# Node stage of a graph and mixture-of-experts layer: row stores split into partitions 0 to 111 and 112 to 124

## Chip, core and metric

One core of one Trainium2 chip runs the whole layer as one program. The metric is the device time of one execution in microseconds (us). The kernel before takes 2685.78 us, the median of 2 runs (2685.64 to 2685.93).

## What is computed

6250 nodes with 256 features, 100,000 edges sorted by destination. Cut to what matters here:

```python
xn = layernorm(x)
# graph branch
q, k, v = xn @ Wq + bq, xn @ Wk + bk, xn @ Wv + bv      # 4 heads of 64
alpha = sum(q[dst] * k[src]) / 8                        # per edge and head
out = segment_softmax_sum(alpha, v[src], dst) + xn @ Wskip + bskip
h = layernorm(xn + out) ; gnn = layernorm(h + gelu(h @ W1 + b1) @ W2 + b2)
# mixing branch: 8 heads of 32, softmax of q over features, of k over nodes
q, k, v = split(xn @ Wqkv)
mix = layernorm((softmax(q) * 32 ** -0.5) @ (softmax(k, nodes).T @ v) @ Wout)
x = x + gnn + mix
x = x + moe(layernorm(x))                               # 8 experts, best 2, gelu
```

## The kernel before

The program is a sequence of stages with a barrier between them: constants, node stage, step tables, edge stage (about 490 to 1740 us), dense stage, expert stage and combine stage. All vectors are kept in tiles of 125 nodes, one node a partition, so that 50 tiles cover the 6250 nodes; every buffer in SBUF has 125 partitions.

The node stage (`node_phase`) is the one that is changed. It goes over the 50 tiles in 25 groups of two (`group_bodies`: three groups written out, a loop with four groups a turn, and the rest written out). For each tile:

- SyncE loads x for a group, two groups ahead (line 291: 250 KB as two runs of 1 KB for each of 125 partitions), into one of two buffers.
- VectorE takes the statistics (332) and normalises (346), GpSimd the reciprocal root (455, 457) and the sum of the normalised row and a bias (464).
- TensorE turns the normalised tile (587), ScalarE keeps the turned copy (526), and TensorE makes three products of 512 columns in fp32 (597): `pqk` (query and key), `pvs` (value and skip), `pmqk` (query and key of the mixing branch). Each has one PSUM buffer, freed by the engine that reads it.
- VectorE reads them out: the query sum `qf` (363), the key and the value into `kv` (365, 369), the skip row into `s1` (374), the maxima and the shifted mix query `eq` (380, 385, 388); ScalarE keeps the mix key (559), takes the exponential of `eq` (561) and keeps a copy of the normalised row (563); VectorE sums it (352, 356), and GpSimd multiplies into `qm` (484).
- The query is cut into three bf16 parts, over several tiles of delay: ScalarE 535, GpSimd 472, ScalarE 541, GpSimd 479. The parts are kept in eight buffers `qp`.
- Four stores to HBM for each tile: SyncE issues `kv` (line 313, 125 rows of 2064 bytes) and `s1` (314, rows of 1024 bytes) of the tile once both are complete, and then `qm` (296, rows of 1024 bytes) of the tile before; ScalarE issues the query parts (547, rows of 1536 bytes) of the tile six before. `kv`, `s1` and `qm` have two buffers each. The engine that refills a buffer waits for the store out of it: VectorE at 365 for `kv` and at 374 for `s1`, GpSimd at 484 for `qm`, ScalarE at 535 for `qp`. A completed transfer adds 16 to its buffer's semaphore.

All engines work through their instructions in the order written, so an engine that waits also delays what stands behind it: behind the `qm` product on GpSimd are the parts of the query, behind those (through their buffers) VectorE's `qf` and ScalarE's parts.

After the tile loop comes the key softmax of the mixing branch: TensorE, VectorE make the maximum over all nodes (616 to 624, 414 to 419), and then VectorE shifts (424), ScalarE exponentiates (575) and TensorE adds up (632) tile by tile. ScalarE issues the last six query stores before its first exponential. The step tables follow, which load the query parts back.

Two later stages already move rows in parts of 112 and 13 partitions: the load of the query parts in `step_tables` (809), and the combine stage with its loads of the experts' outputs (2120) and the stores of the result (2143).

Of the kernel before, what the change touches and what calls it, by code (L numbers as in the profile page):

```python
# [27 lines left out]
P = 125  # L28
NT = N // P
# [12 lines left out]
GU = 4  # L42
CAP = N + P
ETILES = 2 * N // P + NE
SPARE = NE
TU = 6
TW = D + 2
JUNK = (NE + SPARE) * 2 * P
GC = 4
# [26 lines left out]
def ds(start, size):  # L76
    return bass.ds(start, size)


def wait(eng, sem, value):  # L80

    if isinstance(value, int) and value <= 0:
        return
    eng.wait_ge(sem, value)  # L84
# [105 lines left out]
def node_phase(nc, c, used, x, w, kv_d, s1_d, qm_d, q_d):  # L190


    with ExitStack() as ctx:
# [20 lines left out]
        kv = sb("kv", [P, 2, ROW])  # L214
        s1 = sb("s1", [P, 2, D])
        qf = sb("qf", [P, GU, D])
        qr = sb("qr", [P, GU, D])
        qp = sb("qp", [P, 2 * GU, QP, D], BF16)
        eq = sb("eq", [P, 2, D])
        qm = sb("qm", [P, 2, D])  # L220
# [35 lines left out]
        s_qo = [sem(f"q_out{b}") for b in range(2 * GU)]  # L256
# [8 lines left out]
        s_kvo = [sem(f"kv_out{b}") for b in range(2)]  # L265
        s_s1o = [sem(f"s1_out{b}") for b in range(2)]
        s_qmo = [sem(f"qm_out{b}") for b in range(2)]
# [19 lines left out]
        @block.sync  # L287
        def _(sp):
            def load(g):
                wait(sp, s_xn, 2 * (g.i - 1))  # L290
                sp.dma_start(xt[:, g.b, :, :],
                             x[ds(g.i * (2 * P), 2 * P), :].rearrange("(t p) d -> p t d", p=P)).then_inc(s_x[g.b], 16)

            def store_qm(n, b):
                sp.wait_ge(s_qm, n + 1)
                sp.dma_start(qm_d[ds(n * P, P), :], qm[:, b, :]).then_inc(s_qmo[b], 16)

            load(Group(0, 0))
            for k, name in enumerate(("Wq", "Wk")):
                sp.dma_start(wg[:, :, k * D:(k + 1) * D],  # L300
                             w["L0_gnn_" + name].rearrange("(c p) n -> p c n", p=128)).then_inc(s_w[0], 16)
            sp.dma_start(wm[:, :, :], w["L0_mix_Wqkv"].rearrange("(c p) n -> p c n", p=128)).then_inc(s_w[2], 16)
            sp.dma_start(wo[:, :, :], w["L0_mix_Wout"].rearrange("(c p) n -> p c n", p=128)).then_inc(s_w[3], 16)
            load(Group(0, 1))

            def body(g):
                if g.within(0, NGR - 2):
                    load(g.plus(2))
                for j in range(2):
                    n = 2 * g.i + j  # L310
                    sp.wait_ge(s_qk, n + 1)
                    sp.wait_ge(s_vs, n + 1)
                    sp.dma_start(kv_d[ds(n * P, P), :], kv[:, j, :]).then_inc(s_kvo[j], 16)
                    sp.dma_start(s1_d[ds(n * P, P), :], s1[:, j, :]).then_inc(s_s1o[j], 16)
                    if j or g.within(1, NGR):
                        store_qm(n - 1, 1 - j)

            group_bodies(sp, body)
            store_qm(NT - 1, 1)
            for s in (s_kvo, s_s1o, s_qmo):  # L320
                for b in range(2):
                    sp.wait_ge(s[b], 16 * (NT // 2))
            for b in range(2 * GU):
                sp.wait_ge(s_qo[b], 16 * ((NT + 2 * GU - 1 - b) // (2 * GU)))

        @block.vector
        def _(dve):
# [30 lines left out]
            def tile(g, j):  # L358
                n = 2 * g.i + j

                dve.wait_ge(s_g[0], n + 1)
                wait(dve, s_rest, n - GU + 1)
                dve.tensor_tensor(qf[:, Lagged(g, j, 0).half, :], pqk[0:P, 0:D], bias[:, 0, :], ALU.add).then_inc(s_qf, 1)
                wait(dve, s_kvo[j], 16 * g.i)
                dve.tensor_tensor(kv[:, j, 0:D], pqk[0:P, D:2 * D], bias[:, 1, :], ALU.add).then_inc(s_qk, 1)
                if j or g.within(1, NGR):
                    mixq_sum(n - 1, 1 - j)
                dve.wait_ge(s_g[1], n + 1)
                dve.tensor_tensor(kv[:, j, D:ROW].rearrange("p (h v) -> p h v", h=H)[:, :, 0:HD],
                                  pvs[0:P, 0:D].rearrange("p (h v) -> p h v", h=H),  # L370
                                  bias[:, 2, :].rearrange("p (h v) -> p h v", h=H), ALU.add)
                dve.wait_ge(s_xnb, n + 1)
                wait(dve, s_s1o[j], 16 * g.i)
                dve.tensor_tensor(s1[:, j, :], pvs[0:P, D:2 * D], xnb[:, j, :], ALU.add).then_inc(s_vs, 1)
                if j == 0 and g.within(0, NGR - 1):
                    variance(g.plus(1))

                dve.wait_ge(s_g[2], n + 1)
                q3 = pmqk[0:P, 0:D].rearrange("p (h d) -> p h d", h=MH)
                dve.tensor_reduce(hm[:, 0, :], q3, AX, ALU.max).then_inc(s_sm, 1)  # L380
                if j == 0 and not g.within(1, NGR):
                    dve.tensor_copy(rmax[:, :], pmqk[0:P, D:2 * D]).then_inc(s_rm, 1)
                else:
                    dve.wait_ge(s_rm, n)
                    dve.tensor_tensor(rmax[:, :], rmax[:, :], pmqk[0:P, D:2 * D], ALU.max).then_inc(s_rm, 1)
                dve.wait_ge(s_sm, 2 * n + 1)
                wait(dve, s_qm, n - 1)
                dve.tensor_tensor(eq[:, j, :].rearrange("p (h d) -> p h d", h=MH), q3,
                                  hm[:, 0, :].unsqueeze(2).broadcast_to([P, MH, MD]), ALU.subtract).then_inc(s_eqr, 1)
                if j == 0 and g.within(0, NGR - 1):  # L390
                    normalise(g.plus(1))
# [54 lines left out]
        def _(pool):  # L446
# [33 lines left out]

            def mixq(n, j, turn):
                pool.wait_ge(s_rs, n + 1)
                wait(pool, s_qmo[j], 16 * turn)
                pool.tensor_tensor(qm[:, j, :].rearrange("p (h d) -> p h d", h=MH),  # L484
                                   eq[:, j, :].rearrange("p (h d) -> p h d", h=MH),
                                   hm[:, 2, :].unsqueeze(2).broadcast_to([P, MH, MD]), ALU.mult).then_inc(s_qm, 1)
# [24 lines left out]
        def _(act):  # L511
# [17 lines left out]
            def q_high(g, j):  # L529

                t = Lagged(g, j, 1)
                if t.there():
                    act.wait_ge(s_qf, t.n + 1)
                    wait(act, s_qo[t.pos], 16 * t.turn)
                    act.activation(qp[:, t.pos, 0, :], qf[:, t.half, :], ACT.Copy).then_inc(s_hi, 1)

            def q_middle(g, j):
# [5 lines left out]
            def store_q(g, j):  # L543
                t = Lagged(g, j, 6)
                if t.there():
                    act.wait_ge(s_lo, t.n + 1)
                    act.dma_start(q_d[ds(t.n * P, P), :], qp[:, t.pos, :, :].rearrange("p a d -> p (a d)")
                                  ).then_inc(s_qo[t.pos], 16)

            def body(g):  # L550
                for j in range(2):
# [182 lines left out]
def step_tables(nc, c, used, st, src, dst, q_d):  # L734


    with ExitStack() as ctx:
# [65 lines left out]
        @block.scalar  # L803
        def _(act):
            act.wait_ge(s_in, 16 * (4 * (GC + 1) + 1))
            q_rows = q_d.rearrange("(g t p) d -> g p t d", t=NT // QL, p=P)
            for g in range(QL):
                for lo, hi in ((0, 112), (112, P)):
                    act.dma_start(c.slots[lo:hi, 1 + g * (NT // QL):1 + (g + 1) * (NT // QL), :].bitcast(BF16),
                                  q_rows[g, lo:hi, :, :]).then_inc(st.q_in[min(g, 1)], 16)  # L810

# [478 lines left out]
class Routed:  # L1290
# [3 lines left out]
    def __init__(self, ctx, nc):  # L1294
# [8 lines left out]
        self.zeros = sb("zeros", [P, D + 1])  # L1303
        self.junk = sb("junk", [P, NE + SPARE])
        self.loaded = ctx.enter_context(nc.semaphore("x_weights_in"))

        self.tok_d = nc.dram_tensor("token_rows", (NE * CAP + SPARE * P, TW), F32, kind="Internal").ap()
        self.y_d = nc.dram_tensor("expert_rows", (2 * N + JUNK, D), F32, kind="Internal").ap()


def dense_phase(nc, c, xp, w, s1_d, qm_d):
# [6 lines left out]
    with ExitStack() as ctx:  # L1318
# [65 lines left out]
        def _(sp):  # L1384
# [30 lines left out]
            with nc.allow_non_contiguous_dma("one element of each spare row"):  # L1415
                for k in range(SPARE):
                    rows_k = ds(NE * CAP + k * P, P)
                    sp.dma_start(xp.tok_d[rows_k, 0:D + 1], xp.zeros[:, :]).then_inc(s_spare, 16)
                    sp.dma_start(xp.tok_d[rows_k, D + 1:TW], xp.junk[:, NE + k:NE + k + 1]).then_inc(s_spare, 16)
            sp.wait_ge(s_spare, 16 * 2 * SPARE)  # L1420

        @block.gpsimd
        def _(pool):
# [8 lines left out]
                      allow_small_or_imprecise_dtypes=True).then_inc(S["set"], 1)  # L1432
            pool.iota(xp.junk[:, :], pattern=[[2 * P, NE + SPARE]], base=2 * N, channel_multiplier=2,
                      allow_small_or_imprecise_dtypes=True).then_inc(S["set"], 1)
# [660 lines left out]
def combine_phase(nc, c, xp, out):  # L2095


    RC = 4
    PARTS = ((0, 112), (112, P))
    with ExitStack() as ctx:  # L2100
        def sb(name, shape, dt=F32):
            return ctx.enter_context(nc.sbuf_tensor("f_" + name, shape, dt))
# [91 lines left out]
```

## Time and profile before

| | before |
|---|---|
| device time, median of 2 runs | 2685.78 us |
| device time of the profiled execution | 2680.45 us |
| its span, first to last instruction | 2678.4 us |
| mean granted TensorE clock | 0.938 |
| TensorE busy | 2057.7 us (77%) |
| VectorE busy | 2008.4 us (75%) |
| ScalarE busy | 1326.4 us (50%) |
| GpSimd busy | 1483.6 us (55%) |
| moved by DMA | 410.08 MB, mean 153 GB/s |

The shares are means over stages with different limits, so the stage has to be read by itself. Times inside the trace count from the start of the span. The DMA share of a window is the mean busy share of the core's 16 DMA engines, and the granted clock 1.00 is 2.4 GHz, 0.50 is 1.2 GHz. In the tables of issues KB is 1024 bytes.

### The profile page before, as it was taken

Reading aid. Unit: us, or ns where it says so; the run is one execution under the profiler, and the core shown is the slowest. Engines: PE = TensorE matmul, PEld = TensorE weight load, DVE = VectorE, ACT = ScalarE, POOL = GpSimd, SP = SyncE. Lnnn points to the kernel's source line nnn. Section 1 sums busy time; section 2 is a strip of 40 time slices with the busy share of each in tenths; the row PEclk is TensorE's granted clock in tenths of the full one; section 3 lists DMA queues with packets and bytes.
Section 4 is the critical chain, followed back from the end, with each engine's and each line's share of the span. In section 5 each row is a group of like instructions: output and inputs, shape, how many; then the busy total and the mean of one; then the engine's idle time right before and its main releaser. Section 6 shows DMA issues by size and latency. Waiting matters only on the chain. (4 is left out here: it accounts for less than half of the span.)

```text
span 2678.4 us, 53474 instructions
## 1 busy us (share of the span) xinstructions
PE 2057.7 (77%) x9860; PEld 1372.8 (51%) x9861; DVE 2008.4 (75%) x6135; ACT 1326.4 (50%) x4876; POOL 1483.6 (55%) x1664
## 2 busy tenths in 40 slices
PE   8888875577777777777777777748999998498880
PEld 3333343254444444444444444437888886366660
DVE  5555533499999999999999999936888887344446
ACT  2222230077777777777777777833443443122220
POOL 3444410577676767667676677415776777244440
PEclk9999987699999999999999999979999999699995
DMA  3333314877777777777777777442222222233339
GB/s 125 122 122 120 120 55 112 216 229 218 216 210 209 220 204 222 202 208 218 207 221 205 208 220 219 139 141 74 74 67 69 68 68 63 67 98 91 101 87 291
DMA packets 225012, 410.08 MB, mean 153 GB/s; under 512 B 50696, under 2 KB 135148, under 8 KB 224800
## 3 DMA queue, kind: packets, MB, share of 16 engines
q0 software_dynamic: 97024, 259.51, 34.1%
q1 hardware_dynamic: 105802, 121.41, 14.7%
q10 hardware_dynamic: 21974, 27.16, 3.6%
q14 instruction: 180, 1.47, 0.2%
q8 instruction: 32, 0.52, 0.1%
HBM read 336.59 MB, written 70.71 MB: 152 GB/s over the span
## 5 line engine op out<-in xcount | busy, mean ns | idle before, releaser
L992 POOL DMA_INDIRECT e_kv<-kv_rows,e_idx x880 | 860.4, 978 | 370.9 <-issue 225.7
L1149 ACT ACTIVATE e_wv<-e_kv,e_ex 128x65 f32<-128x65 f32 x3520 | 859.0, 338 | 25.9 <-issue 22.4
L1218 PE MATMUL e_pa<-e_wv,e_oh 128*125 128x260 f32 x1760 | 498.5, 406 | 22.7 <-ACT e_wv L1149 10.6
L1207 PE MATMUL e_pq<-slots,e_ohT 125*128 x2640 | 401.5, 285 | 65.7 <-DVE e_ohT L1018 56.4
L1207 PEld LDWEIGHTS e_pq<-slots,e_ohT 125*128 125x128 bf16 x2640 | 229.9, 99 | 272.7 <-issue 220.7
L1218 PEld LDWEIGHTS e_pa<-e_wv,e_oh 128*125 128x125 f32 x1760 | 299.4, 190 | 90.6 <-ACT e_wv L1149 22.7
L1026 DVE TENSOR_TENSOR e_prod<-e_pq,e_kv 128x512 f32<-128x512 f32 x440 | 295.3, 671 | 53.1 <-issue 30.1
L1032 DVE TENSOR_REDUCE e_score<-e_prod 128x8 f32<-128x512 f32 x440 | 298.7, 679 | 4.8 <-issue 0.6
L1917 POOL DMA_INDIRECT expert_rows<-m_y,m_dest x108 | 127.5, 1180 | 189.7 <-DVE m_y L1999 182.0
L1047 DVE SCALAR_TENSOR_TENSOR slots<-slots,e_keep,e_pa 125x260 f32 x440 | 209.3, 476 | 13.3 <-PE e_pa L1218 7.2
L1771 PE MATMUL d_pffn<-d_W,d_fT 128*125 128x256 f32 x800 | 188.1, 384 | 0.0
L1010 DVE TENSOR_TENSOR e_oh<-iota,e_row 128x250 f32<-128x250 f32 x440 | 178.0, 405 | 3.4 <-issue 2.8
L1797 PE MATMUL d_ph<-d_hT,d_W 128*128 128x250 f32 x800 | 173.1, 374 | 0.0
L1771 PEld LDWEIGHTS d_pffn<-d_W,d_fT 128*125 128x125 f32 x800 | 148.0, 190 | 20.5
L1797 PEld LDWEIGHTS d_ph<-d_hT,d_W 128*128 128x128 f32 x800 | 142.4, 189 | 26.9
L1170 ACT ACTIVATE e_seg<-e_seg 68x128 f32<-68x128 f32 x55 | 17.0, 309 | 271.7 <-DVE e_seg L1093 271.7
L1452 POOL DMA_INDIRECT token_rows<-d_tok,d_idx x100 | 126.3, 1263 | 28.9 <-issue 25.7
L1727 ACT ACTIVATE d_fT<-d_ph,d_bf 128x250 f32<-128x250 f32 x200 | 93.8, 469 | 89.4 <-PE d_ph L1797 89.4
L484 POOL TENSOR_TENSOR n_qm<-n_eq,n_hm 125x256 f32<-125x256 f32 x50 | 30.8, 615 | 182.6 <-DMA mixq_rows<-n_qm 168.1
L1018 DVE TENSOR_SCALAR e_ohT<-e_rb,lane 125x256 bf16<-125x256 bf16 x440 | 125.4, 285 | 7.3 <-DMA e_rb<-step_rows 7.3
L597 PE MATMUL n_pmqk<-n_wm,n_xnT 128*125 128x512 f32 x200 | 103.0, 640 | 35.1 <-ACT n_kmix L559 35.1
L2033 ACT ACTIVATE m_hid<-m_hid 125x256 f32<-125x256 f32 x108 | 45.0, 417 | 169.3 <-DVE m_hid L1986 169.3
(289 smaller groups left out, 3421.9 us busy)
## 6 DMA issues: line engine op xcount, KB each, us to landing
e_rb<-step_rows SPq DMA_DIRECT2D x110, 256.0 KB
e_kv<-kv_rows,e_idx POOLq DMA_INDIRECT x880, 4.1
m_tk<-token_rows SPq DMA_DIRECT2D x108, 126.0 KB
kv_rows<-n_kv SPq DMA_DIRECT2D x50, 252.0 KB
f_ya<-expert_rows SPq DMA_DIRECT2D x25, 448.0 KB
query_parts<-n_qp ACTq DMA_DIRECT2D x50, 187.5 KB
slots<-query_parts ACTq DMA_DIRECT2D x5, 1680.0 KB
n_xt<-in_x_dram SPq DMA_DIRECT2D x25, 250.0 KB
```

The costliest lines, as they stand in the source:

```text
L992: pool.indirect_dma_start(out=kv[:, r, j, :], out_offset=None, in_=kv_d[:, :], in_offset=bass.IndirectOffsetOnAxis(ap=idx[:, k.ring, 2 * s ...
L1010: dve.tensor_tensor(oh[:, s % OR, :, :], c.iota[0:EP, 0:P].unsqueeze(1).broadcast_to([EP, 2, P]), st.row[:, ds((k.c * SPC + s) * 2, 2)].un ...
L1026: dve.tensor_tensor(prod[:, :, :], pq[s % 2][0:EP, :].rearrange("p (j d) -> p j d", j=2), kv[:, k.place(s, KVR), :, 0:D], ALU.mult).then_i ...
L1032: dve.tensor_reduce(score[:, k.ring, :, 2 * s:2 * s + 2].rearrange("p h j -> p j h"), prod[:, :, :].rearrange("p j (h d) -> p j h d", h=H) ...
L1047: dve.scalar_tensor_tensor(slot, slot, st.keep[:, ds(q, 1)], pa[s % 2][0:P, 0:SLOT], ALU.mult, ALU.add).then_inc(S["added"], 1)
L1149: m = act.activation(w4[:, j, h, :], kv[:, k.place(s, KVR), j, D + h * VH:D + (h + 1) * VH], ACT.Copy, scale=ex[:, k.ring, h, 2 * s + j:2 ...
L1207: m = pe.matmul(pq[s % 2][0:EP, j * D:(j + 1) * D], ohT[:, s % OR, j, :], c.slots[:, ds(n + 1, 1), part * D // 2:(part + 1) * D // 2] .rea ...
L1218: m = pe.matmul(pa[s % 2][0:P, 0:SLOT], oh[:, s % OR, j, :], wv[:, k.place(s, WR), j, :], start=j == 0, stop=j == 1)
L1452: pool.indirect_dma_start(out=xp.tok_d[:, :], out_offset=bass.IndirectOffsetOnAxis(ap=idx[:, m.q, 2 * k + t:2 * k + t + 1], axis=0), in_=t ...
L1771: x = pe.matmul(pffn[0:P, t * D:(t + 1) * D], fT[:, f, t * P:(t + 1) * P], W2[:, f, :], start=f == 0, stop=f == NF - 1)
L1797: x = pe.matmul(ph[f % 2][:, 0:2 * P], W1[:, cc, f * 128:(f + 1) * 128], hT[:, cc, :], start=cc == 0, stop=cc == KC - 1)
L1917: pool.indirect_dma_start(out=xp.y_d[:, :], out_offset=bass.IndirectOffsetOnAxis(ap=dest[:, t.place(TU):t.place(TU) + 1], axis=0), in_=y[: ...
```

## The change

Each of the four stores of a tile is issued as two transfers, one of partitions 0 to 111 and one of partitions 112 to 124. Both add 16 to the same semaphore, so every wait for a store counts in 32. The loads of x and all other stages are unchanged; `PARTS`, which the combine stage had of its own, now stands at the top of the file, and `step_tables` uses it by name.

```diff
+PARTS = ((0, 112), (112, P))
@@ node_phase, SyncE
             def store_qm(n, b):
                 sp.wait_ge(s_qm, n + 1)
-                sp.dma_start(qm_d[ds(n * P, P), :], qm[:, b, :]).then_inc(s_qmo[b], 16)
+                for lo, hi in PARTS:
+                    sp.dma_start(qm_d[ds(n * P + lo, hi - lo), :], qm[lo:hi, b, :]).then_inc(s_qmo[b], 16)
...
                     sp.wait_ge(s_qk, n + 1)
                     sp.wait_ge(s_vs, n + 1)
-                    sp.dma_start(kv_d[ds(n * P, P), :], kv[:, j, :]).then_inc(s_kvo[j], 16)
-                    sp.dma_start(s1_d[ds(n * P, P), :], s1[:, j, :]).then_inc(s_s1o[j], 16)
+                    for lo, hi in PARTS:
+                        sp.dma_start(kv_d[ds(n * P + lo, hi - lo), :], kv[lo:hi, j, :]).then_inc(s_kvo[j], 16)
+                    for lo, hi in PARTS:
+                        sp.dma_start(s1_d[ds(n * P + lo, hi - lo), :], s1[lo:hi, j, :]).then_inc(s_s1o[j], 16)
...
-                    sp.wait_ge(s[b], 16 * (NT // 2))
+                    sp.wait_ge(s[b], 32 * (NT // 2))
...
-                sp.wait_ge(s_qo[b], 16 * ((NT + 2 * GU - 1 - b) // (2 * GU)))
+                sp.wait_ge(s_qo[b], 32 * ((NT + 2 * GU - 1 - b) // (2 * GU)))
@@ node_phase, VectorE
-                wait(dve, s_kvo[j], 16 * g.i)
+                wait(dve, s_kvo[j], 32 * g.i)
...
-                wait(dve, s_s1o[j], 16 * g.i)
+                wait(dve, s_s1o[j], 32 * g.i)
@@ node_phase, GpSimd
-                wait(pool, s_qmo[j], 16 * turn)
+                wait(pool, s_qmo[j], 32 * turn)
@@ node_phase, ScalarE
-                    wait(act, s_qo[t.pos], 16 * t.turn)
+                    wait(act, s_qo[t.pos], 32 * t.turn)
...
                     act.wait_ge(s_lo, t.n + 1)
-                    act.dma_start(q_d[ds(t.n * P, P), :], qp[:, t.pos, :, :].rearrange("p a d -> p (a d)")
-                                  ).then_inc(s_qo[t.pos], 16)
+                    for lo, hi in PARTS:
+                        act.dma_start(q_d[ds(t.n * P + lo, hi - lo), :], qp[lo:hi, t.pos, :, :].rearrange("p a d -> p (a d)")
+                                      ).then_inc(s_qo[t.pos], 16)
```

## Rows read from the trace of the kernel before

**Rows 1.** The page's first line: span and instructions.

```profile
span 2678.4 us, 53474 instructions
```

**Rows 2.** Windows: us, busy by engine (instructions), PE clock, DMA share, GB/s.

```profile
24.00:61.30 37.30, 37.30 (x99) 16.78 (x98) 27.04 (x87) 14.09 (x43) 18.07 (x30) 1.00 0.33 112
61.30:343.10 281.80, 240.73 (x575) 101.27 (x574) 155.64 (x509) 81.10 (x248) 120.40 (x202) 0.96 0.33 121
2620.00:2660.00 40.00, 0.00 (x0) 0.00 (x0) 31.30 (x72) 0.00 (x0) 0.00 (x0) 0.50 1.05 334
```

**Rows 3.** Waits, 100 to 340 us: who waited for whom, total, times, longest.

```profile
POOL n_qm L484 <- DMA mixq_rows<-n_qm: 139.0, 35, 5.4
...
DVE n_qf L363 <- POOL n_qr L472: 41.9, 18, 2.4
...
DVE n_kv L365 <- DMA kv_rows<-n_kv: 22.6, 20, 1.4
```

**Rows 4.** Timeline of VectorE, q sums 3, 9 and 50: start, us.

```profile
28.98 0.42 DVE L363 TENSOR_TENSOR n_qf<-n_pqk,n_bias 125x256 f32<-125x256 f32 x1 [0.63 <-PE n_pqk L597]
...
61.28 0.42 DVE L363 TENSOR_TENSOR n_qf<-n_pqk,n_bias 125x256 f32<-125x256 f32 x1 [0.72 <-POOL n_qr L472]
...
343.11 0.42 DVE L363 TENSOR_TENSOR n_qf<-n_pqk,n_bias 125x256 f32<-125x256 f32 x1 [0.63 <-PE n_pqk L597]
```

**Rows 5.** The page's DMA issues of the node stage, KB each.

```profile
kv_rows<-n_kv SPq DMA_DIRECT2D x50, 252.0 KB
...
query_parts<-n_qp ACTq DMA_DIRECT2D x50, 187.5 KB
...
n_xt<-in_x_dram SPq DMA_DIRECT2D x25, 250.0 KB
skip_rows<-n_s SPq DMA_DIRECT2D x50, 125.0 KB
mixq_rows<-n_qm SPq DMA_DIRECT2D x50, 125.0 KB
```

**Rows 6.** Timeline of TensorE, one tile from pmqk to pmqk.

```profile
46.82 1.88 PE L597 MATMUL n_pmqk<-n_wm,n_xnT 128*125 128x512 f32 x4
...
52.19 1.02 PE L597 MATMUL n_pmqk<-n_wm,n_xnT 128*125 128x512 f32 x2
```

**Rows 7.** Timeline of SyncE's queue, all issues of one pair of tiles.

```profile
189.09 3.83 SPq L313 DMA_DIRECT2D kv_rows<-n_kv  x1
193.10 0.26 SPq L314 DMA_DIRECT2D skip_rows<-n_s  x1
193.57 2.26 SPq L296 DMA_DIRECT2D mixq_rows<-n_qm  x1
196.33 0.45 SPq L313 DMA_DIRECT2D kv_rows<-n_kv  x1
196.97 1.08 SPq L314 DMA_DIRECT2D skip_rows<-n_s  x1
198.14 0.62 SPq L296 DMA_DIRECT2D mixq_rows<-n_qm  x1
199.04 2.53 SPq L291 DMA_DIRECT2D n_xt<-in_x_dram  x1
```

**Rows 8.** Combine stage's load issues: ns min/median/max, first and last start.

```profile
L2120 SPq DMA_DIRECT2D f_ya<-expert_rows x50: 309/382/544, 2616.2 to 2667.2; - x50
```

**Rows 9.** Query stores' issues on ScalarE, columns as in rows 8.

```profile
L547 ACTq DMA_DIRECT2D query_parts<-n_qp x50: 268/269/2382, 53.3 to 356.9; - x50
```

**Rows 10.** Timelines at the end of the tile loop, VectorE, GpSimd and ScalarE.

```profile
347.21 0.42 DVE L388 TENSOR_TENSOR n_eq<-n_pmqk,n_hm 125x256 f32<-125x256 f32 x1
...
352.00 0.61 POOL L484 TENSOR_TENSOR n_qm<-n_eq,n_hm 125x256 f32<-125x256 f32 x1 [1.54 <-DMA mixq_rows<-n_qm]
...
355.27 1.47 POOL L479 TENSOR_TENSOR n_qp<-n_qr,n_qp 125x256 bf16<-125x256 f32 x2
...
359.35 0.72 ACT L575 ACTIVATE n_ek<-n_ek 125x256 f32<-125x256 f32 x2 [3.60 <-issue]
```

More of the change, by code:

```diff
@@ L807, in _ @@
             for g in range(QL):
-                for lo, hi in ((0, 112), (112, P)):
+                for lo, hi in PARTS:
                     act.dma_start(c.slots[lo:hi, 1 + g * (NT // QL):1 + (g + 1) * (NT // QL), :].bitcast(BF16),
@@ L2098, in combine_phase @@
     RC = 4
-    PARTS = ((0, 112), (112, P))
     with ExitStack() as ctx:
```

## The prediction, made before the change was run

> **What bounds the kernel now.** I read the page first, for the size of the stage that is changed: the profiled execution took 2680.45 us, 2678.4 of them its span [rows 1], and the node stage is the first part of it, 50 tiles of 125 rows. Then the windows of that stage. From 24 to 61.3 us TensorE is busy all the time at a granted clock of 1.00; from 61.3 to 343.1 us it is busy 240.73 of 281.8 us, though its work for a tile is the same. The DMA share is 0.33 in both [rows 2]. That number is the key. In the window 2620 to 2660 us, in which the combine stage moves its rows in transfers of 112 and 13 partitions, the share reaches 1.05 at 334 GB/s [rows 2], so all 16 DMA engines can be full. 0.33 / 1.05 x 16 = 5.0: in the node stage five engines are full and eleven idle, for over 300 us. Its rate then stands at 121 GB/s, 24.2 GB/s for each of the five.
>
> The waits of 100 to 340 us say whom it hurts: GpSimd waits 139.0 us in total for the landing of a mix-query store, VectorE's q sum 41.9 us for GpSimd's rest behind that, and VectorE's key copy 22.6 us for the landing of a key/value store [rows 3]. All three are one cause, a buffer that is still being stored.
>
> The starts of the q sum (line 363) give the period. The third is at 28.98, the ninth at 61.28 and the last, the fiftieth, at 343.11 us [rows 4]: (61.28 - 28.98) / 6 = 5.38 us a tile before the backlog bites, (343.11 - 61.28) / 41 = 6.87 us after. Both have an explanation of their own. A tile moves 252 + 187.5 + 125 + 125 KB of stores and half of a 250 KB load [rows 5], 814.5 KB or 834 kB; at 121 GB/s that is 6.89 us, the slow period. TensorE from one pmqk product to the next takes 52.19 - 46.82 = 5.37 us without a gap [rows 6], the fast one. In the fast part the demand is 834 kB / 5.38 us = 155 GB/s against 112 served [rows 2], so the backlog grows until the double buffers are full; that is why the good pace ends at the ninth tile.
>
> **The change part by part.** Each of the four stores of 125 rows becomes one of 112 and one of 13; semaphore counts are doubled to match. The loads of x stay as they are, as does every other stage: the list of parts only moves to the top of the file.
>
> *Transfers.* I take it that 112 rows go over 16 engines with 7 rows each and 13 rows over 13 engines, since the same two shapes filled all engines in the combine stage [rows 2]. A row of all four stores is 689.5 / 125 = 5.52 KB. A low-numbered engine then gets 8 rows, 44.1 KB, and a fifth of the load, 25 KB: 70.8 kB a tile. At 24.2 GB/s that is 2.93 us, at the combine stage's 334 / 16 = 20.9 GB/s it is 3.39 us. Either is under 5.37, so the engines stop being the bound and no backlog forms.
>
> The Trainium skill's page "DMA: Bandwidth & Descriptors", in "Why a DMA increments its semaphore by 16 and not by 1", states that a transfer uses the largest count up to 16 that divides the outer dimension of both sides: 5 for 125, 16 for 112, 13 for 13. By that rule the sum is the one just made, and it agrees with the 5.0 of the windows.
>
> *The new floor.* With no buffer late, TensorE is next. It was fully busy at clock 1.00 for 37 us [rows 2], and everything around it kept up then: VectorE 27.04, ScalarE 14.09, GpSimd 18.07 busy of 37.3. So the remaining 41 intervals shrink from 6.87 to 5.38 us: 281.83 - 41 x 5.38 = 61.2 us saved.
>
> *Issues on SyncE.* A pair of tiles had 6 stores and 1 load, and has 12 and 1. The combine stage's issues of just these shapes take 0.38 us (median, 0.54 at most) [rows 8]: 13 x 0.38 = 4.9 us a pair, at most 7.0, against 10.76. Hidden under TensorE. Queued behind a later issue on SyncE are the store of the mix query and the load of x two groups ahead; both have a tile's time or more to spare. SyncE takes some 6 x 0.38 = 2.3 us until a tile's stores are all out, and a buffer is used again two tiles, 10.8 us, later.
>
> *Issues on ScalarE.* One more of 0.27 us a tile [rows 9]. ScalarE is busy 14.09 of 37.3 us in the fast part [rows 2], so it costs nothing there. In the drain of the last six query stores it is on the path: some 0.3 us behind the last one.
>
> *The end of the tile loop.* After the last tile the key softmax pass can't begin until ScalarE has drained the query stores. VectorE's last shift is at 347.21; GpSimd's last mix query starts only at 352.00, having waited for a store to land; its last two query parts start at 355.27 and take 1.47; ScalarE's first exponential of the pass comes at 359.35, after 3.60 us of issuing [rows 10]. Without late stores the shift ends at 347.63, two ScalarE and two VectorE operations (0.4, 0.4, 0.4, 0.2 us) bring the mix query to about 349.1, the same 4.74 us of GpSimd work end at 353.8, and with two issues ScalarE is free at 354.4. That is 4.9 us less. The pass itself, the tables and all later stages start earlier and are otherwise untouched.
>
> *Sum.* 61.2 + 4.9 = 66.1 us off the profiled 2680.45, so 2614. The median of the runs shown is 5.3 us above the profiled execution, and the difference carries over: 2685.8 - 66 = 2620 us.
>
> **Rivals.** *No spreading* (0.07). The HBM side of these stores is one contiguous block, unlike that of the combine stage, whose transfers have two runs a partition; if the split over engines goes by that, or if five engines is a property of the queue in this stage, the two transfers share the same five engines. Nothing gets faster, 13 issues are hidden in 13.7 us, and the time stays at 2686. For it: no row shows a contiguous store on 16 engines. Against: the count of 5 fits the 125 partitions.
> The Trainium skill's page "DMA: Bandwidth & Descriptors" has a rule that speaks against the change, in "Rules for kernel authors": two transfers to separate groups of partitions aren't worth it, since both go over the same engines. By it the time stays at 2686, as just said. Its ground is that one transfer already uses all 16; the share of 0.33 [rows 2] says that here it doesn't.
>
> *Partial spreading* (0.07). The 13 rows go to one engine, or a chain in the tile that the backlog hid gives a period between the two. With 13 + 7 = 20 rows on one engine it gets 110.3 + 25 KB = 138.6 kB, 5.73 us a tile: 0.35 x 41 = 14 us are lost again, 2634 us. Against the first: in the combine stage such an engine would carry (13 + 7) / 125 of 334 GB/s, 53 GB/s, over twice the 24.2 that an engine reaches here.
>
> *SyncE becomes the bound* (0.04, the one on the other side). In the backlog the pair of tiles at 189 us spent 3.83, 0.26, 2.26, 0.45, 1.08 and 0.62 us on its stores and 2.53 on the load [rows 7]. If that is the cost of writing a transfer's descriptors and not a full queue's push-back, doubling the stores gives 2 x 8.50 + 2.53 = 19.5 us a pair, 9.77 a tile, 2.9 more than now: + 119 us over 41 tiles, about 2805 us. It decides from 13.74 / 13 = 1.06 us an issue; from 10.76 / 13 = 0.83 us on it eats into the gain. Against it: the same kinds of issue span 0.26 to 3.83 us in one pair, which the push-back explains and the size doesn't, and the combine stage never went over 0.54 [rows 8].
>
> *The clock* is no case of its own. If the granted clock stays at the mean of 0.96 [rows 2], some of the stage being at the lower level, the period is 5.38 / 0.96 = 5.60 and 9 us are lost, 2629. It fell in the stretch in which TensorE stood idle between tiles and not in the one in which it was busy throughout, so I expect 1.00.
>
> **How the numbers follow.** The forecast has 0.82, with 2612 to 2631 as its own range: below, the floor of TensorE allows no more than 61.2, the end of the loop perhaps 2 us more, and runs differ by a few us; above, the clock. To leave out less than 2 in 10 the range reaches to the partial case, 2634. A measurement of this kernel can tell about 2% from no change, 53.7 us, so faster means under 2632: the forecast and part of the partial case, 0.85. Within 2% are no spreading and the rest of the partial one, 0.11. Slower is SyncE, 0.04.
>
> **What the new profile would show.** Right: starts of the q sum 5.4 us apart to the last, (28.98 + 47 x 5.38 = 282 us instead of 343.11); the DMA share of the stage falling below 0.33 while its rate rises to about 155 GB/s; no waits on the landing of the three kinds of stores; SyncE issues of 0.3 to 0.5 us; the first exponential of the key pass 11 us after the last q sum, not 16. Wrong: a share still at 0.33 (no spreading), SyncE issues above 0.83 us (SyncE), a period between 5.4 and 6.9 us with TensorE waiting for ScalarE or VectorE (a hidden chain), or a gain given back behind 420 us, in stages that I take as unchanged.

## The result and the profile after

The changed kernel takes 2616.24 us (median of 2 runs, 2614.08 and 2618.41); the ratio to the kernel before is 0.9741, with a 95% interval of 0.9699 to 0.9783. The forecast was 2620 with a range of 2612 to 2634. The profiled execution took 2614.08 us, 66.4 less than that of before; the sum had given 66.1.

The page's first line, and the windows of the node stage (columns as in [rows 2]):

```profile
span 2612.0 us, 53974 instructions
...
24.00:61.30 37.30, 37.30 (x99) 16.78 (x98) 27.06 (x86) 13.55 (x40) 17.78 (x31) 1.00 0.41 122
61.30:282.00 220.70, 220.70 (x577) 99.51 (x576) 159.42 (x510) 84.56 (x250) 122.07 (x203) 1.00 0.51 155
```

TensorE is busy all of the tile loop at a granted clock of 1.00, and DMA moves 155 GB/s where it moved 121 [rows 2]. The q sums number 3, 9 and 50 in VectorE's timeline, to be set against [rows 4]:

```profile
29.41 0.42 DVE L367 TENSOR_TENSOR n_qf<-n_pqk,n_bias 125x256 f32<-125x256 f32 x1 [0.63 <-PE n_pqk L602]
...
61.71 0.42 DVE L367 TENSOR_TENSOR n_qf<-n_pqk,n_bias 125x256 f32<-125x256 f32 x1 [0.72 <-POOL n_qr L476]
...
281.69 0.42 DVE L367 TENSOR_TENSOR n_qf<-n_pqk,n_bias 125x256 f32<-125x256 f32 x1 [0.63 <-PE n_pqk L602]
```

The last 41 intervals take (281.69 - 61.71) / 41 = 5.37 us each, TensorE's own time for a tile [rows 6]. The longest waits of 100 to 280 us (columns as in [rows 3]):

```profile
POOL n_qm L488 <- DVE n_hm L360: 66.9, 34, 2.5
ACT n_xnT L530 <- PE n_pT L592: 43.2, 34, 1.5
ACT n_kmix L564 <- DVE n_eq L392: 39.9, 29, 1.9
```

No engine waits for the landing of a store any more; GpSimd waits for VectorE, as its order of work has it. SyncE, which now has waits for work (its own waits in the same stretch, and the issues of one pair of tiles in its timeline, against [rows 7]; "x2" merges the two parts of a store and the gap between them):

```profile
SPq L314 <- DVE n_s L378: 65.1, 34, 2.9
```

```profile
101.89 0.82 SPq L316 DMA_DIRECT2D kv_rows<-n_kv  x2
102.91 0.82 SPq L318 DMA_DIRECT2D skip_rows<-n_s  x2
103.82 0.76 SPq L298 DMA_DIRECT2D mixq_rows<-n_qm  x2
104.86 0.30 SPq L292 DMA_DIRECT2D n_xt<-in_x_dram  x1
107.26 0.82 SPq L316 DMA_DIRECT2D kv_rows<-n_kv  x2
108.28 0.82 SPq L318 DMA_DIRECT2D skip_rows<-n_s  x2
109.31 0.83 SPq L298 DMA_DIRECT2D mixq_rows<-n_qm  x2
```

The end of the tile loop, GpSimd and ScalarE, against [rows 10]:

```profile
287.70 0.62 POOL L488 TENSOR_TENSOR n_qm<-n_eq,n_hm 125x256 f32<-125x256 f32 x1 [1.49 <-DVE n_hm L360]
...
290.78 1.67 POOL L483 TENSOR_TENSOR n_qp<-n_qr,n_qp 125x256 bf16<-125x256 f32 x2
...
290.87 3.30 ACTq L552 DMA_DIRECT2D query_parts<-n_qp  x8
294.22 0.72 ACT L580 ACTIVATE n_ek<-n_ek 125x256 f32<-125x256 f32 x2 [2.94 <-issue]
```

Where the time went, from the starts in the two traces: the last q sum comes 343.11 - 281.69 = 61.4 us earlier, the first exponential of the key pass 359.35 - 294.22 = 65.1 us earlier, and the span is 66.4 us shorter. All but about 1 us of the gain is made in the node stage, and nothing of it is given back behind it.

How many engines a transfer really uses can be counted. The DMA packets under 512 bytes of 100 to 280 us are all 4 bytes long in both traces, and they are read here as marks of completion, one for each engine of a transfer. The packets of this stretch, before and after:

```profile
DMA packets 16912, 21.83 MB, mean 121 GB/s; under 512 B 588, under 2 KB 13593, under 8 KB 16912
```

```profile
DMA packets 24403, 27.46 MB, mean 153 GB/s; under 512 B 3955, under 2 KB 20262, under 8 KB 24401
```

180 us are 26.2 tiles before and 33.5 after. With 5 engines for each of four stores and for the load of two tiles, 4 x 5 + 2.5 = 22.5 a tile, 590 are due before, and there are 588. With 16 + 13 for each store it is 4 x 29 + 2.5 = 118.5 a tile, 3970, and there are 3955. By the rule in the Trainium skill's page "DMA: Bandwidth & Descriptors", in "Why a DMA increments its semaphore by 16 and not by 1", a transfer of 125 rows uses 5 engines, one of 112 rows 16 and one of 13 rows 13, and each engine in use marks its end by itself. Both counts agree with it.

### The profile page after: what moved, and what is told of

It is laid out like the page before. It is cut to its first block and busy times, and to the rows that moved or that the text cites. A ratio compares the mean times of both kernels' runs of the same rounds, so it can differ in the third digit from the quotient of the medians.

```text
span 2612.0 us, 53974 instructions
## 1 busy us (share of the span) xinstructions
PE 2037.0 (78%) x9860; PEld 1366.1 (52%) x9861; DVE 2012.2 (77%) x6135; ACT 1329.5 (51%) x4876; POOL 1487.1 (57%) x1664
## 5 line engine op out<-in xcount | busy, mean ns | idle before, releaser
L1154 ACT ACTIVATE e_wv<-e_kv,e_ex 128x65 f32<-128x65 f32 x3520 | 859.0, 337 | 28.1 <-issue 16.2
L1223 PEld LDWEIGHTS e_pa<-e_wv,e_oh 128*125 128x125 f32 x1760 | 298.8, 189 | 91.1 <-ACT e_wv L1154 22.5
L1991 DVE TENSOR_TENSOR m_hid<-m_pu,x_be 125x256 f32<-125x256 f32 x108 | 45.9, 425 | 106.3 <-PE m_pt L2060 40.6
L2069 PE MATMUL m_pu<-x_We,m_tkT 128*125 x432 | 118.7, 397 | 0.5 <-issue 0.5
```

What stands on the lines that cost most here:

```text
L1154: m = act.activation(w4[:, j, h, :], kv[:, k.place(s, KVR), j, D + h * VH:D + (h + 1) * VH], ACT.Copy, scale=ex[:, k.ring, h, 2 * s + j:2 ...
L1223: m = pe.matmul(pa[s % 2][0:P, 0:SLOT], oh[:, s % OR, j, :], wv[:, k.place(s, WR), j, :], start=j == 0, stop=j == 1)
```

## The experiments

The theory: the stage runs at the pace of the fullest of three things, namely TensorE (5.37 us a tile), the busiest DMA engine (its bytes at 24.2 GB/s), and SyncE's issues. The rivals: two transfers for each store help by themselves, wherever they are cut; only the store that is waited for counts; each transfer more costs its share. Each kernel is compared with the kernel before, run beside it.

### The same two transfers, cut where they don't spread

```diff
+CUT = ((0, 115), (115, P))
-for lo, hi in PARTS:          # at the four stores
+for lo, hi in CUT:
```

> The same number of transfers and bytes as in the change, but split at partition 115 (115 and 10 rows) in place of 112. Theory (what counts is how many DMA engines a shape of rows is spread over, here 5 for 115 and 10 for 10): a low-numbered engine gets 23 + 1 rows of 5.52 KB and 25 KB of load, 161.2 kB a tile, at 24.2 GB/s 6.66 us; the tile period goes back to 6.6 to 6.7 us from the ninth tile on, the stage waits for stores again, and the time is about 2616 + 41 x 1.28 + 4 = 2672 us (2660 to 2682). The issues on SyncE become long again, over 0.6 us on the mean. Rival (two transfers in flight for each store are what helps, wherever the cut is): 2616 us, period 5.37.

Measured: 2677.48 us, ratio 0.9973 (0.9962 to 0.9985). The window, two waits and the packets of 100 to 280 us:

```profile
100.00:280.00 180.00, 149.87 (x365) 64.80 (x366) 99.96 (x330) 53.39 (x162) 79.16 (x133) 0.97 0.38 124
...
POOL n_qm L489 <- DMA mixq_rows<-n_qm: 98.5, 26, 5.0
...
DVE n_kv L370 <- DMA kv_rows<-n_kv: 17.0, 15, 1.7
...
DMA packets 18340, 22.28 MB, mean 124 GB/s; under 512 B 1666, under 2 KB 14946, under 8 KB 18339
```

Moving the cut by three partitions takes back seven eighths of the gain. The rate of 124 GB/s is 834 / 124 = 6.73 us a tile (6.66 expected; 834 kB is what a tile moves), and the waits for landings are back. That is the change undone in its effect with all its transfers still there, so the number of transfers isn't what helps.

### A cut that spreads half as well

```diff
+CUT = ((0, 100), (100, P))
-for lo, hi in PARTS:          # at the four stores
+for lo, hi in CUT:
```

> Split at partition 100 (100 and 25 rows: 10 and 5 engines). Theory (there is a threshold, the 5.37 us of TensorE): a low-numbered engine gets 10 + 5 rows of 5.52 KB and 25 KB of load, 110.4 kB a tile, at 24.2 GB/s 4.56 us, still under 5.37, so the time is that of the change, 2616 us (2612 to 2622), period 5.37, with no wait for a store. Rival (every step of spreading gives its share, since latency and not the rate of the busiest engine counts): between 2616 and 2672, near 2635.

Measured: 2620.50 us, ratio 0.9757 (0.9737 to 0.9778). Window and packets of the same stretch:

```profile
100.00:280.00 180.00, 180.00 (x471) 81.19 (x470) 129.16 (x414) 68.28 (x201) 101.27 (x168) 1.00 0.50 154
...
DMA packets 22773, 27.74 MB, mean 154 GB/s; under 512 B 2106, under 2 KB 18576, under 8 KB 22771
```

TensorE is never idle. The last q sum stands 261.0 us behind the first, against 261.1 in the change. This kernel and the one before it have the same number of engines in a store, 10 + 5 and 5 + 10: 62.5 completions a tile, 2106 in 33.5 tiles here, 1666 in some 26.7 tiles there. What differs is the rows of the busiest engine, 15 against 24. So it is the busiest engine's load, and below a threshold it costs nothing: the 4.56 us worked out for it are under 5.37.

### The key/value store alone

```diff
+WHOLE = ((0, P),)
-for lo, hi in PARTS:          # at skip, mix-query and query-part stores,
+for lo, hi in WHOLE:          # whose waits count in 16 again
```

> Only the key/value store is split at 112, the three other stores stay one transfer of 125 rows. Theory (load of the busiest engine): 8 rows of 2064 bytes, 25 rows of 3584 bytes and 25 KB are 131.7 kB, at 24.2 GB/s 5.44 us, just over TensorE's 5.37: a slow backlog, 2616 + 41 x 0.07 = 2619 us (2615 to 2626). Rival (each store's own late landing counts, and the mix-query store was the one most waited for): GpSimd goes on waiting for the mix-query store in most tiles and the gain is half or less, 2650 us or more.

Measured: 2624.13 us (2615.87 to 2629.07), ratio 0.9783 (0.9766 to 0.9801). Window and longest wait of 100 to 280 us:

```profile
100.00:280.00 180.00, 178.98 (x465) 80.26 (x464) 125.08 (x411) 66.60 (x198) 99.62 (x167) 1.00 0.45 153
...
POOL n_qm L489 <- DMA mixq_rows<-n_qm: 73.7, 30, 3.7
```

GpSimd still waits for the mix-query store, 73.7 us in total, and yet TensorE is idle for only 1 us in 180: a wait that is long and costs next to nothing. From first to last q sum it is 263.1 us, 2 more than in the change, and the last 41 intervals take 5.42 us each, 5.44 expected. One transfer more for each tile brings nearly all of the gain, since it takes 17 of 25 rows of 2064 bytes off the busiest engine. The rival, that the store most waited for must be the one to be split, is wrong.

### The load alone

```diff
+for lo, hi in PARTS:          # the four stores are whole, as before
+    sp.dma_start(xt[lo:hi, g.b, :, :], rows[lo:hi, :, :]).then_inc(s_x[g.b], 16)
```

> The four stores whole, as in the kernel before; only the load of x is split at partition 112. Theory (bytes of the busiest engine, whichever way they go): 25 rows of 5.52 KB and 8 rows of 1 KB are 149.4 kB, 6.17 us a tile at 24.2 GB/s, so 0.70 us a tile less than before from about the ninth tile on: 2686 - 41 x 0.70 = 2657 us (2648 to 2668), still with waits for the stores. Rival (only the stores matter, since only they are waited for; the loads are never late): 2686 us.

Measured: 2656.59 us, ratio 0.9884 (0.9865 to 0.9902). The same window and its packets:

```profile
100.00:280.00 180.00, 158.29 (x405) 70.17 (x404) 109.82 (x362) 57.16 (x173) 84.40 (x143) 1.00 0.38 134
...
DMA packets 18998, 24.08 MB, mean 134 GB/s; under 512 B 991, under 2 KB 15415, under 8 KB 18998
```

834 / 134 = 6.22 us a tile, 6.17 expected, and 2657 us was the time worked out. No engine but VectorE once, at the start, ever waited for a load, and still splitting the loads takes 28 us off the stage (294.9 us from first to last q sum against 322.6): bytes on a full engine cost the same whoever waits for them. The busiest engine's bytes thus fit at five points: 166.8 kB, from which the rate of 24.2 GB/s was taken, 161.2, 149.4 and 131.7 kB, whose times it gave within 2%, and 110.4 kB, which is under the floor.

### The load as well, and the query store whole

```diff
+for lo, hi in PARTS:          # on top of the change
+    sp.dma_start(xt[lo:hi, g.b, :, :], rows[lo:hi, :, :]).then_inc(s_x[g.b], 16)
```

> The load of x split too, on top of the change. Theory (TensorE is the bound, DMA is hidden): nothing, 2616 us (2610 to 2624), last query sum 261 us after the first, as in the change; the share of the stage still about 0.5. Rival (the load is the last transfer on five engines and still costs the stage something): 2 us or more less between the first and the last query sum.

```diff
-for lo, hi in PARTS:          # the change, with the query-part store in one again
+for lo, hi in WHOLE:
     act.dma_start(q_d[ds(t.n * P + lo, hi - lo), :], ...)
```

> SyncE's three stores split, the query store whole. Theory (TensorE is the bound and the busiest engine has room): 8 rows of 4112 bytes, 25 rows of 1536 and 25 KB are 96.9 kB, 4.0 us at 24.2 GB/s, so the period stays 5.37; ScalarE's drain at the end of the loop issues 4 stores in a row in place of 8, so the first exponential of the key pass comes about 11.2 us after the last query sum and not 12.5: 1.3 us less than the change, about 2615. Rival (the late landing of the query store holds up ScalarE, or a whole store takes an engine's time from the split ones): a period above 5.4 and a time above 2625.

> The change as it is, on the chip of the other three kernels of this group, so that they have their own yardstick: 2616 us (2610 to 2624).

Measured, on one chip: the change again 2617.68 us, ratio 0.9752 (0.9736 to 0.9768); with the load 2622.30, 0.9765 (0.9749 to 0.9782); with the query store whole 2618.33, 0.9751 (0.9735 to 0.9767). The three intervals overlap. From first to last q sum all three take 260.5 us. With TensorE full, further spreading is worth nothing, and with the query store the change did more than was needed. ScalarE's drain at the end of the loop, query store whole:

```profile
290.25 2.37 ACTq L553 DMA_DIRECT2D query_parts<-n_qp  x4
292.67 0.72 ACT L581 ACTIVATE n_ek<-n_ek 125x256 f32<-125x256 f32 x2 [2.01 <-DVE n_ek L429]
```

Four issues in a row in place of eight. The first exponential of the key pass comes 272.12 us after the first q sum, against 273.06 in the change run beside it: 0.9 us, 1.3 expected, and too little to be seen in the time of a run. None of these beats the change by more than its measurement is uncertain.

### More transfers for the same spread

```diff
+QUARTERS = ((0, 48), (48, 96), (96, 112), (112, P))
-for lo, hi in PARTS:          # at SyncE's three stores, which count in 64
+for lo, hi in QUARTERS:
```

> The three stores of SyncE in four parts each (0 to 47, 48 to 95, 96 to 111, 112 to 124; 16, 16, 16 and 13 engines), the query store in two as in the change: 24 issues and a load for a pair of tiles where the change has 12 and a load. Theory (an issue costs SyncE some 0.41 us back to back when nothing pushes back, and this is only hidden while a pair's issues fit in 10.74 us): 24 x 0.41 and gaps of 0.2 us between stores and 0.5 for the load make 11.6 us a pair, 5.8 a tile, 2616 + 47 x 0.43 = 2636 us (2622 to 2655), SyncE's queue without a gap and TensorE idle a little in each tile. Rival (issues are hidden or cheaper in larger number): 2616 us, period 5.37. Rival (issues cost what they did in the backlog, 1.4 us): far over 2750 us.

Measured: 2662.37 us, ratio 0.9919 (0.9903 to 0.9936), above my range. SyncE's timeline for one pair of tiles:

```profile
161.06 0.30 SPq L293 DMA_DIRECT2D n_xt<-in_x_dram  x1
161.70 1.85 SPq L317 DMA_DIRECT2D kv_rows<-n_kv  x4
163.74 1.82 SPq L319 DMA_DIRECT2D skip_rows<-n_s  x4
165.77 1.84 SPq L299 DMA_DIRECT2D mixq_rows<-n_qm  x4
167.93 1.84 SPq L317 DMA_DIRECT2D kv_rows<-n_kv  x4
169.96 1.82 SPq L319 DMA_DIRECT2D skip_rows<-n_s  x4
171.87 1.68 SPq L299 DMA_DIRECT2D mixq_rows<-n_qm  x4
173.83 0.30 SPq L293 DMA_DIRECT2D n_xt<-in_x_dram  x1
```

173.83 - 161.06 = 12.8 us for 25 issues, 0.51 each all in, and the trace has no wait of SyncE of 100 to 280 us: it has become the bound. GpSimd again waits for landings, 96.5 us in that stretch against 102.1 before the change, though the busiest engine has only 8 rows of each store: here the stores are issued late, and the same wait has another cause. I had taken 0.41 for an issue and 0.2 between stores and come to 11.6. The mechanism of the rival on the other side is real, at another price: the issue costs 0.51 us and not 1.4. It starts to cost when a pair has more than 10.74 / 0.51 = 21 issues; the change has 13.

To test that threshold, three parts, 19 issues:

```diff
+THIRDS = ((0, 64), (64, 112), (112, P))
-for lo, hi in PARTS:          # at SyncE's three stores, which count in 48
+for lo, hi in THIRDS:
```

> SyncE's three stores in three parts each (0 to 63, 64 to 111, 112 to 124), the query store in two. Theory (an issue takes 0.52 us of SyncE's queue all in, from the 12.9 us for 25 issues of the run with four parts; the threshold is 10.74 / 0.52 = 20 issues a pair): 18 + 1 issues are 9.9 us a pair, still hidden, period 5.37, 2616 us (2611 to 2624), with SyncE waiting for work for some 0.4 us a tile. Rival (every transfer more costs its share, as four parts cost 46 us for 12 more issues): near 2639 us.

Measured: 2639.70 us, ratio 0.9834 (0.9818 to 0.9851). The time is the rival's. Three issues of a store in SyncE's timeline:

```profile
154.97 1.61 SPq L317 DMA_DIRECT2D kv_rows<-n_kv  x3
156.77 1.60 SPq L319 DMA_DIRECT2D skip_rows<-n_s  x3
158.47 1.54 SPq L299 DMA_DIRECT2D mixq_rows<-n_qm  x3
```

Three take 1.6 us where four took 1.85, so an issue is dearer here, and SyncE again had no wait. The instructions' own durations say which: in the key/value and skip stores the parts of 64 rows take 0.48 us, those of 48 rows 0.44, those of 13 rows 0.31 (medians), where the run with four parts had 0.32 for every one, the 48 rows included. Two kernels to tell the number from the shape:

```diff
+THIRDS = ((0, 32), (32, 112), (112, P))
```

> Three parts again (19 issues a pair), cut at 32 and 112 in place of 64 and 112, so that no part has 64 rows. In the run with parts of 64, 48 and 13 rows an issue took 0.48, 0.44 and 0.31 us of SyncE, in that with 48, 48, 16 and 13 rows 0.32 each. Theory (the count of issues times some 0.52 us all in is the law, and the cut at 64 was dearer for a reason of its own): 0.32 us an issue, 9.9 us a pair, hidden under 10.74, period 5.37, 2617 us (2612 to 2624), with SyncE waiting for work. Rival (three parts are dear in themselves): issues over 0.4 us, SyncE without a wait, near 2640 us.

```diff
+THIRDS = ((0, 48), (48, 112), (112, P))
```

> Three parts cut at 48 and 112: 48, 64 and 13 rows, 16, 16 and 13 engines, the same rows for each engine as before. If a part of 64 rows is what is dear, its issue takes 0.48 us and that of 48 rows 0.32, 9.9 + 6 x 0.16 = 10.9 us a pair, just over the threshold, about 2621 us (2615 to 2630). If it is the cut at 64 (a part that starts or ends there), all are at 0.32 and the time is 2617. If it is the number of three, both first parts are over 0.4 and the time is near 2640.

Measured: with 32, 80 and 13 rows 2622.05 us, ratio 0.9756 (0.9738 to 0.9773); with 48, 64 and 13 rows 2642.32, 0.9842 (0.9825 to 0.9858). SyncE's waits of 100 to 280 us and three issues of a store, first kernel:

```profile
SPq L315 <- DVE n_s L379: 14.5, 30, 1.0
...
155.38 1.33 SPq L317 DMA_DIRECT2D kv_rows<-n_kv  x3
```

And the second, in which it had no wait:

```profile
150.78 0.30 SPq L293 DMA_DIRECT2D n_xt<-in_x_dram  x1
...
157.14 1.66 SPq L317 DMA_DIRECT2D kv_rows<-n_kv  x3
...
162.55 0.30 SPq L293 DMA_DIRECT2D n_xt<-in_x_dram  x1
```

The same number of transfers, 19 a pair, is hidden in one and not in the other. With 32 + 80 + 13 rows an issue takes 0.32 us in the median (0.35 to 0.37 for the second and third part of the mix query), SyncE has 14.5 us of waiting left in 33.5 tiles (0.43 a tile, 0.4 expected), and the last q sum stands at 260.5 us from the first, as in the change. With 64 rows the part itself takes 0.53 to 0.55 us and the issue of 13 rows behind it 0.40 to 0.46. So the law of the count holds, and a part of 64 rows is the exception. I had put the second kernel at 2621, with only the part of 64 rows dearer: the direction was right and the size was not, as the issue behind it is slowed too and the pair comes to 162.55 - 150.78 = 11.8 us, not 10.9.

## Why the prediction was right, point by point

- *Five engines full.* Right, and the completions count them: 588 against 590 due.
- *The fast period carries on.* 5.37 us a tile at a granted clock of 1.00 for all 41 intervals; 61.4 us saved up to the last q sum, 61.2 forecast.
- *The spread.* 16 and 13 engines, 3955 completions against 3970 due. "No spreading" fell with this: a contiguous block on the HBM side spreads like the others. "Partial spreading" too.
- *SyncE's issues.* Hidden, as forecast, but dearer than the 4.9 us a pair of the sum: it waited for work 65.1 of 180 us, so its work was (180 - 65.1) / 33.5 x 2 = 6.9 us a pair, the upper bound of 7.0. The step took the length of the instruction, 0.38 us, for the whole cost, and left out what stands between two issues: 13 x 0.53 = 6.9.
- *The push-back.* That issues of up to 3.83 us [rows 7] were a full queue and not the writing of descriptors is shown: the key/value rows in two parts took 0.32 us each in the median and 0.46 at most once the engines had room, and with the cut at 115 single issues of them took up to 3.69 us again. Single issues of the skip rows still took up to 1.89 us in the change, and why isn't shown.
- *The end of the loop.* 3.7 us and not 4.9: the first exponential comes 12.5 us after the last q sum, against 16.2. GpSimd was as forecast, its last mix query 6.0 us behind the last q sum and its parts 4.75 us long. The step that was mis-sized is ScalarE's drain: I counted two issues behind the last part, but it had eight to write in a row, 3.30 us. The run with the query store whole confirms it by getting 0.9 us back.
- *The DMA share.* Wrong. I expected it below 0.33, and it rose to 0.51. At 155 GB/s and 22.9 GB/s for an engine (121 / (0.33 x 16)) even an ideal spread gives 0.42; the eleven idle engines don't make the share fall, only more bytes in less time make it rise. The rest of the way to the 0.50 of 100 to 280 us is packets that last longer. By the durations in the two traces, all packets of that stretch come to 44.0 us a MB before and 52.5 after. Of these 8.5 us only 1.0 are the added marks of completion, which take 9 ns each (all 3955 of them 35 us out of 1441). The packets of 1 KB rows take 46 ns in the median both times and 46.4 and 54.2 ns in the mean, so some of them last much longer in the change; what holds these up isn't shown. The cut at 100 says the same: it has 2106 marks and a share of 0.50 too. Nothing in the sum hung on it, but as a sign to look for it would have misled.
- *The remaining 1 us* between the gain at the key pass (65.1) and in the span (66.4) is in later stages and less than runs differ by: the change alone was seen at 2614.08 to 2623.11. That the sum of 66.1 us meets the measured 66.4 so closely is in part luck: 1.2 us too much for the end of the loop and 1.3 us that it didn't have for the later stages cancel.

## What to carry over

Before counting bytes against the full DMA rate, count how many engines a transfer's outer dimension allows it; 125 rows went over five, and a cut at 112 into two transfers made it sixteen. Then work out the bytes of the busiest engine, loads and stores of all queues together, and compare them with the compute of the same stretch: below it more spreading buys nothing, and splitting the widest rows alone may do. An issue has a price of its own, here 0.5 us of its queue, so don't cut finer than the spread needs.

## What the runs showed that was not expected

- A part of 64 rows is dear to issue: 0.48 to 0.55 us, where parts of 13, 16, 32, 48, 80 and 112 rows took 0.31 to 0.37 in the median when none of 64 rows stood before them, and it slows the issue behind it (48 rows 0.44, 13 rows 0.40 to 0.46 us). In two kernels this was worth some 20 us. Why is open; the spread over engines is the same, 16, as for 32, 48 and 80 rows: with 16 + 16 + 13 for SyncE's stores 166.5 marks of completion a tile are due, and there are 5073 and 5040 in 30.5 and 30.2 tiles with a part of 64 rows, 5613 in 33.5 without. Bytes are not the reason, as rows of 2064 and of 1024 bytes behave alike.
- An engine waited 73.7 us in 180 for a store in the kernel with the key/value store split alone, at a cost to the stage of about 2 us. The total of a wait says nothing of its price when there is slack behind it.
- Spreading the stores made DMA busier for the same bytes, 52.5 us of packets a MB against 44.0. The added marks of completion are an eighth of that, and the rest is open.
